# Score products of 128 keys issued as four products of 32 keys

## What was changed

The 128 keys of a tile are cut into four groups of 32. For each group and each head a product of 32 channels by 32 keys is issued, which writes 32 partitions of the head's bank. Operands, banks, waits and signals stay as they were.

```diff
+KEYS = 32
...
                 def scores(tile, p, safe):
                     c, jt = tile // T, tile % T
-                    for h in HEADS[p]:
-                        rows = slice(D * h, D * h + D)
-                        last = mm(BK[bank(tile, h)], K[rows, jt * P:(jt + 1) * P], Q[rows, c * CH:(c + 1) * CH], stop=safe)
+                    for k in range(0, P, KEYS):
+                        for h in HEADS[p]:
+                            rows = slice(D * h, D * h + D)
+                            last = mm(BK[bank(tile, h)][k:k + KEYS, :], K[rows, jt * P + k:jt * P + k + KEYS],
+                                      Q[rows, c * CH:(c + 1) * CH], stop=safe)
                     if not safe:
```

## The program it belongs to

```python
qkv = jnp.einsum('bxyc,cf->bxyf', x, w_qkv)
q, k, v = jnp.split(qkv, 3, axis=-1)      # each to (B, 4096, 4 heads, 32)
q = l2norm_axis1(q)
k = l2norm_axis1(k)
sim = jnp.einsum('bihd,bjhd->bhij', q, k) * SCALE
attn = jax.nn.softmax(sim, axis=-1)
out = jnp.einsum('bhij,bjhd->bhid', attn, v)
...
out = jnp.einsum('bxyd,dc->bxyc', out, w_out) + b_out
```

## The kernel as it stood

| | |
|---|---|
| time, median of 3 runs | 2998.06 us (2989.6 to 3000.32) |
| span of the profiled execution | 2983.9 us |
| PE busy | 2855.2 us, 96% |
| PE weight loads busy | 972.4 us, 33% |
| DVE busy | 2521.5 us, 85% |
| ACT busy | 2408.6 us, 81% |
| PE, DVE, ACT busy in the 100 us from 300 us | 99.27, 86.67, 92.98 us |
| score products (records) | 8192, busy 1167.8 us, mean 640 ns |
| value products on KE (records) | 6144, busy 815.0 us, mean 604 ns |

### Its profile

How to read it: one execution, slowest core, us unless ns; L and a number is a source line. 1 busy time by engine, 2 the same in 40 slices (tenths; PEclk the granted TensorE clock), 3 DMA queues, 4 the chain that set the end, 5 groups by cost and what they waited for, 6 DMA issues and landing times.

```text
span 2983.9 us, 52137 instructions
## 1 busy us (share of the span) xinstructions
PE 2855.2 (96%) x20270; PEld 972.4 (33%) x20270; DVE 2521.5 (85%) x3555; ACT 2408.6 (81%) x3137; POOL 711.7 (24%) x726
## 2 busy tenths in 40 slices
PE   6999999998899999999889999999989999999998
PEld 3222222274422222228432222223833222222383
DVE  5888889877888898987788888898778888888877
ACT  4999999954799999985479999997548999999744
POOL 1122222213312222211432222211152222122115
PEclk9999999999999999999899999999989999999999
DMA  2655555500265555550035556555003555555400
GB/s 84 117 110 111 109 111 110 111 16 14 64 119 105 111 113 111 112 104 2 22 75 112 111 108 114 110 104 100 1 22 63 113 110 111 108 100 114 86 1 29
DMA packets 72078, 257.00 MB, mean 86 GB/s; under 512 B 8160, under 2 KB 10240, under 8 KB 71808
## 3 DMA queue, kind: packets, MB, share of 16 engines
q0 software_dynamic: 64512, 234.91, 41.6%
q1 hardware_dynamic: 7296, 18.51, 1.7%
HBM read 10.12 MB, written 8.39 MB: 6 GB/s over the span
## 4 chain that ended last, share of the span: by engine, by line
PE 87%; ACT 6%; DVE 5%; issue 1%; DMA 0%; SPq 0%; POOL 0%; POOLq 0%; DVEq 0%; ACTq 0%
PE BK L1115 85%; ACT EA L564 2%; ACT KE L564 2%; PE BK L1120 1%; DVE ST L678 1%; ACT KE L581 1%; ACT K L618 1%; ACT SMC L553 0%; DVE X L926 0%; DVE X L1093 0%; DVE RU L672 0%; DVE RU L671 0%; PE BK L1488 0%; DMA WEXP<-in_L_ffn_expert_w 0%; DVE GST L719 0%
## 5 line engine op out<-in xcount | busy, mean ns | idle before, releaser
L888 DVE TENSOR_TENSOR XT<-XT,KE 128x512 f32<-128x512 f32 x1344 | 1572.4, 1226 | 149.4 <-ACT KE L564 147.1
L564 ACT ACTIVATE KE<-BK 128x512 f32<-128x512 f32 (+1 forms) x1536 | 1490.5, 1023 | 128.1 <-PE BK L1115 33.3
L1115 PE MATMUL BK<-Q,K 32*128 32x512 f32 x8192 | 1167.8, 640 | 18.5 <-ACT KE L564 12.2
L1115 PE MATMUL BK<-KE,V 128*32 128x512 f32 x6144 | 815.0, 604 | 5.2 <-ACT SMC L553 5.2
L448 POOL DMA_DIRECT2D RM<-EA x448 | 392.8, 959 | 1510.8 <-ACT EA L564 656.3
L1115 PEld LDWEIGHTS BK<-Q,K 32*128 32x128 f32 x8192 | 319.9, 183 | 874.7 <-ACT KE L564 626.2
L564 ACT ACTIVATE EA<-BK 128x512 f32<-128x512 f32 (+1 forms) x512 | 497.6, 1026 | 28.1 <-PE BK L1115 1.2
L1115 PEld LDWEIGHTS BK<-KE,V 128*32 128x32 f32 x6144 | 125.3, 108 | 582.7 <-issue 533.0
L1115 PE MATMUL BK<-EA,V 128*32 128x512 f32 x2048 | 272.7, 604 | 0.0
L1115 PE MATMUL BK<-WEXP,XT 128*128 128x512 f32 x512 | 241.2, 619 | 9.3 <-DVE X L1093 9.3
L646 ACT ACTIVATE RM<-BK,GT 128x128 f32<-128x128 f32 x512 | 145.1, 371 | 127.5 <-PE BK L1115 117.2
(11 more groups left out here) (187 smaller groups left out, 1718.5 us busy)
## 6 DMA issues: line engine op xcount, KB each, us to landing
RM<-EA POOLq DMA_DIRECT2D x224, 768.0 KB, 6.7
RM<-EA POOLq DMA_DIRECT2D x224, 256.0 KB, 3.3
XN<-in_x SPq DMA_DIRECT2D x16, 512.0 KB, 5.7
out<-X SPq DMA_DIRECT2D x16, 512.0 KB, 2.6
WEXP<-in_L_ffn_expert_w SPq DMA_DIRECT2D x1, 512.0 KB, 6.6
CONST<-in_consts SPq DMA_DIRECT2D x1, 384.0 KB, 5.7
WQKV<-in_L_conv_w_qkv SPq DMA_DIRECT2D x1, 192.0 KB, 2.2
WQKV<-in_L_attn_W_qkv SPq DMA_DIRECT2D x1, 192.0 KB, 5.9
```

The lines of the kernel that those rows point to most:

```text
L564: nc.scalar.activation(exps(jt, p), scored(c * T + jt, p).rearrange("p a n -> p (a n)"), ACT.Exp, scale=SCALE0).then_inc(s_exp, 1)
L888: v.tensor_tensor(acc, acc, exps(jt, p), ALU.add).then_inc(s_adds, 1)
L1115: return nc.tensor.matmul(o, lhsT, rhs, start=start, stop=stop, skip_group_check=shared)
```

## Expected

The prediction took TensorE to bound the attention stage and added 0.12 us to each of 1024 score blocks: 2998 + 123, about 3120 us. It gave 8 times in 10 between 2920 and 3400 us, with 0.60 for slower by over 0.5%.

## Measured

The edit hardly moved the run time (+0.37%).

The changed kernel takes 3004.85 us (median of 20 runs, 2997.77 to 3008.16) against 2990.79 us before (20 runs, 2985.89 to 3000.53). The ratio is 1.0037, with a 95% interval of 1.0028 to 1.0046: 14 us slower, less than half a per cent, where 123 us were forecast.

What follows compares the result with a forecast made beforehand.

Steps and rivals of the forecast that it cites:

- What bounds the stage: Attention stage: TensorE bounds it, with 87% of the chain that ended last, alternating score and value blocks without a gap.
- Streaming unchanged: Score block: 16 tiles stream the same 512 columns twice each, so the block's streaming time should stay.
- Products start one behind another: Score block: 8 loads and 8 products become 32 and 32, all on the path, staggering first tile to last.
- the way to a faster kernel that the prediction named: Score block: sixteen tiles start as closely as the value block's four, falling to 0.99 us; 92 us go; faster: 0.30.
- The net of loads and starts: Score block: shorter loads against more instructions, estimated at 0.12 us more in each block, 1024 x 0.12 = 123 us.

## Looking back

### Why the prediction was right or wrong

The forecast was slower, 3120 us, with 0.12 us more in each score block; measured were 3004.85 us, slower by 14 us of 2990.79, and 0.016 us more in a block. The size was wrong by a factor of nine. That the direction came right is luck: it hangs on the difference of two terms of about equal size, which the prediction did not price apart, and with groups of 64 keys instead of 32 the sign turned.

- **What bounds the stage: right.** TensorE sets the end. With a third of ScalarE's longer exponentials left out, the kernels before and after still lay 15.8 us apart (2969.71 and 2985.47 us), and with three quarters of the scores left out in seven of eight chunks the time fell by 85 us to 2919.63 us, where the shorter blocks alone gave 90. ScalarE costs some 20 us, at the turns of the chunks, and hides nothing of the change.
- **Streaming unchanged: right.** Each tile has two records of a product, and the second one, ahead of which its load has ended, lasts 587 ns with four tiles of 128 columns and with sixteen of 32.
- **Products start one behind another: right.** Leaving out twelve of the sixteen 32-column tiles shortened the block from 1.09 to 0.99 us, eight of them to 1.02. That is about 8 ns for each further tile, 0.10 us in a block, 1024 x 0.10 = 102 us. So the way to a faster kernel that the prediction named, sixteen tiles that start as closely as four (0.99 us a block, 2906 us), did not open. The Trainium skill, "TensorE: Matmul & The Clock Gate", section "Measured speedup vs the span model", puts about 4 ns on each further tile. Here the measured price is about twice that: from 4 to 8 tiles the median block grows by 27 ns, 7 ns a tile, and from 8 to 16 by 69 ns, 9 ns a tile.
- **The net of loads and starts: this term failed.** The prediction took the loads' total time divided by their number (39 and 20 ns) for the price of a load, and guessed +0.12 us in a block between two limits: 32 loads one after another, 0.64 us, or side by side, 0.16. The loads overlap: one took 183 ns with 128 columns and 103 ns with 32, and the 32 together took 0.25 us. What counts in the block is not their sum. Four tiles of 128 columns took 1.07 us, four of 64 columns 1.02 and four of 32 columns 0.99, so the narrow tiles win back 0.08 us, 1024 x 0.08 = 82 us, nearly all that the twelve further tiles cost. The mean load falls by the same, from 183 to 129 to 103 ns: the block loses what one load loses. The Trainium skill, the same page, section "Step-by-step: what each phase is for", says that a load's time goes by its columns and not by its rows; this trace agrees, with 103 ns for 32 rows by 32 columns and 108 ns for 128 rows by 32.

**The main cause of the measured outcome** is that these two nearly cancel: +0.10 us for twelve more tiles, -0.08 us for tiles of 32 instead of 128 columns. The median block grew by 0.016 us, from 1.071 to 1.087, which is 16 us in 1024 blocks for the 14 us measured. The two prices also foretold a kernel that had not run yet: with groups of 64 keys they gave 1.05 us and 2965 to 2975 us, and it took 1.04 to 1.05 us and 2965.94 us, 1% faster than the kernel before (ratio 0.9895, interval 0.9872 to 0.9917).

Open is in part what in the wide tile costs. It is not the streaming of its second record, which takes 587 to 588 ns with 128, 64 and 32 columns, and 0.538 us pass from its start to the next block at all three. The whole price lies ahead of it, in the first record (692, 638 and 612 ns), which starts with the block's first load. The price fits that load's to a few nanoseconds, 80 and 26 to 27 ns, but no run had wide loads with narrow products.

### What to carry to other kernels

In this kernel, where score and value blocks of different shapes alternate, the loads at the head of a score block start with the block, and the tiles' width is paid once a block. Between two value blocks of one shape four loads started 0.43 us ahead of their block, and the blocks lay 0.89 us apart in place of 1.00; no run changed the shape alone. Cutting the stationary operand, the one that is loaded, into more tiles trades the width against a price for each tile. Price both from kernels with few tiles and look for the turning point: of the three sizes tried here the best was 64 columns, with 1.07 us (4 x 128), 1.04 to 1.05 us (8 x 64) and 1.09 us (16 x 32), as about 8 ns a tile and 80 ns for 96 columns give. A time that hardly moves after a large change may be two terms that cancel, and a middle size shows it.

### What the runs showed that was not expected

Sixteen tiles of the array worked at once at no cost but their start: up to 32 product records overlap at 401.88 us, and from the last start of a second record to the next block pass 0.517 to 0.518 us in the median with 4, 8 and 16 tiles. The program fetches more instructions, 5.90 MB for 2.74 MB, at 0.8% instead of 0.4% of the DMA engines' time. No wait of TensorE was put down to it, but the waits for which the profile shows no cause rose from 4.5 to 8.0 us. And ScalarE, with two exponentials of a mean 1.02 us in each step, kept up with a step of 1.99 us, 0.99 of scores and 1.00 of values: its instructions overlap, 1536 of a mean 1.022 us in 1488.6 us of busy time.
